# Float32 Gram products ahead of the bf16 ones, and the query product behind q and k

## The edit

On TensorE a half's Gram products are split into the float32 ones (`gram_main`) and the bf16 ones (`gram_last`). The first half's bf16 products move behind the second half's float32 products, so that the four bf16 products of a tile are adjacent. The query product moves from behind the Gram products to behind the q and k products. On ScalarE the eviction of bank 0 moves from ahead of the eviction of the transposed norm (`xnt`) to behind it.

```diff
@@ ScalarE
                     act.activation(x1t[:, slot, :], xt_ps_t, ACT.Copy).then_inc(xt_done, 1)
-                    if on(2):
-                        act.wait_ge(vs_ps, i - 1)
-                    act.wait_ge(g_ps, 2 * i + 1)
-                    act.activation(g_sb[:, slot, 0:2, :], gram_bank[0][...], ACT.Copy).then_inc(g_done, 1)
                 if on(5):
...
                     act.activation(xnt[:, s, :], xnt_ps_t, ACT.Identity, bias=W("beta"), scale=W("gamma")).then_inc(xnt_done, 1)
                 if on(0):
+                    if on(2):
+                        act.wait_ge(vs_ps, i - 1)
+                    act.wait_ge(g_ps, 2 * i + 1)
+                    act.activation(g_sb[:, slot, 0:2, :], gram_bank[0][...], ACT.Copy).then_inc(g_done, 1)
                     act.wait_ge(g_ps, 2 * i + 2)
                     act.activation(g_sb[:, slot, 2:4, :], gram_bank[1][...], ACT.Copy).then_inc(g_done, 1)
@@ TensorE
-                def gram(half):
+                def gram_main(half):
                     pair = [(2 * half + n, gram_bank[half][:, n * GW:(n + 1) * GW]) for n in range(2)]
                     for n, (b, o) in enumerate(pair):
                         mm(o, c_sb[:, slot, b, 0, 0:D], c_sb[:, slot, b, 0, :], start=n == 0, stop=False)
                         mm(o, c_sb[:, slot, b, 1, 0:D], c_sb[:, slot, b, 1, :], start=False, stop=False)
+
+                def gram_last(half):
+                    pair = [(2 * half + n, gram_bank[half][:, n * GW:(n + 1) * GW]) for n in range(2)]
                     for n, (b, o) in enumerate(pair):
                         last = mm(o, clw[:, slot, b, 0:D], clm[:, slot, b, :], start=False, stop=n == 1)
                     last.then_inc(g_ps, 1)
...
-                    gram(0)
+                    gram_main(0)
...
                 if on(0):
-                    gram(1)
-                    pe.wait_ge(xt_done, j + 1)
-                    pe.wait_ge(g_done, 2 * j + 1)
-                    mm(qt_ps_t, W("xwq"), x1t[:, slot, :], start=True, stop=True).then_inc(qt_ps, 1)
+                    gram_main(1)
+                    gram_last(0)
+                    gram_last(1)
                 if on(5):
                     pe.wait_ge(xnt_done, j - 4)
                     mm(q_ps_t, W("awq"), xnt[:, other, :], start=True, stop=True)
                     mm(k_ps_t, W("awk"), xnt[:, other, :], start=True, stop=True).then_inc(qk_ps, 1)
+                if on(0):
+                    pe.wait_ge(xt_done, j + 1)
+                    pe.wait_ge(g_done, 2 * j + 1)
+                    mm(qt_ps_t, W("xwq"), x1t[:, slot, :], start=True, stop=True).then_inc(qt_ps, 1)
```

More of the change, by code:

```diff
@@ L513, in cross @@
                     act.activation(x1t[:, slot, :], xt_ps_t, ACT.Copy).then_inc(xt_done, 1)
-                    if on(2):
-                        act.wait_ge(vs_ps, i - 1)
-                    act.wait_ge(g_ps, 2 * i + 1)
-                    act.activation(g_sb[:, slot, 0:2, :], gram_bank[0][:, 0:2 * GW].rearrange("p (b n) -> p b n", b=2), ACT.Copy).then_inc(g_done, 1)
                 if on(5):
@@ L525, in cross @@
                 if on(0):
+                    if on(2):
+                        act.wait_ge(vs_ps, i - 1)
+                    act.wait_ge(g_ps, 2 * i + 1)
+                    act.activation(g_sb[:, slot, 0:2, :], gram_bank[0][:, 0:2 * GW].rearrange("p (b n) -> p b n", b=2), ACT.Copy).then_inc(g_done, 1)
                     act.wait_ge(g_ps, 2 * i + 2)
```

## What the kernel has to compute

```python
x = x + cross(layernorm(x), ctx, ctx)   # x: 128 x 32 x 128, ctx: 128 x 257 x 128, float32
x = x + self_attn(layernorm(x))         # relative positions, softmax, 16 heads of 8
x = x + ffn(layernorm(x))               # 8 routed experts, top 2, and 2 shared ones

def cross(q, k, v):                     # no softmax: the scores are used as they are
    Q, K, V = heads(q @ wq.T + bq), heads(k @ wk.T + bk), heads(v @ wv.T + bv)
    score = einsum('bhqd,bhkd->bhqk', Q, K) / dk
    out = einsum('bhqk,bhkd->bhqd', score, V)
    return layernorm(q + join(out) @ wo.T + bo)
```

## Baseline

| | before |
|---|---|
| time, median of 3 runs | 461.91 us |
| time of the profiled execution | 462.44 us |
| span of the profiled execution | 460.7 us |
| TensorE matmul busy | 430.3 us, 93% |
| TensorE weight load busy | 336.3 us, 73% |
| VectorE busy | 353.5 us, 77% |
| GpSimd busy | 244.9 us, 53% |
| ScalarE busy | 218.8 us, 47% |
| granted TensorE clock, mean | 0.97 |
| TensorE's share of the chain that ended last | 87% |

### Its profile

The page is one execution under the profiler, slowest core; times in us unless marked ns, Lnnn a source line. Parts: engine busy times, 40 slices in busy tenths (PEclk is TensorE's granted clock), DMA queues, the critical chain, the costliest instruction groups (busy, mean ns, idle before and its releaser), DMA issues.

```text
span 460.7 us, 18885 instructions
## 1 busy us (share of the span) xinstructions
PE 430.3 (93%) x7202; PEld 336.3 (73%) x7202; DVE 353.5 (77%) x1457; ACT 218.8 (47%) x613; POOL 244.9 (53%) x465
## 2 busy tenths in 40 slices
PE   7899999999999999998889888886899999999996
PEld 7888999988888888885445556654477677677674
DVE  6787888876677767766556678874699999999994
ACT  1123444444454444544467767765244344444442
POOL 6756666666655566545556577772333344443331
PEclk9899999999999999998589999999799999999999
DMA  5986333355434669352336554200000000000000
GB/s 148 252 230 185 99 98 98 97 140 160 127 108 142 166 194 262 105 140 67 93 123 175 153 160 121 70 5 1 0 14 17 19 19 17 18 19 12 20 19 23
DMA packets 50409, 45.09 MB, mean 98 GB/s; under 512 B 3792, under 2 KB 42384, under 8 KB 50192
## 3 DMA queue, kind: packets, MB, share of 16 engines
q1 hardware_dynamic: 49920, 43.79, 33.4%
q10 hardware_dynamic: 400, 0.10, 0.1%
HBM read 31.19 MB, written 10.58 MB: 91 GB/s over the span
## 4 chain that ended last, share of the span: by engine, by line
PE 87%; DVE 4%; issue 3%; ACT 2%; DMA 2%; POOL 0%; SPq 0%; ACTq 0%; DVEq 0%; POOLq 0%
PE psum L1065 8%; PE psum L1054 6%; PE psum L1055 6%; PE psum L938 6%; PE psum L867 6%; PE psum L868 6%; PE psum L969 5%; PE psum L990 4%; PE psum L1009 4%; PE psum L1043 4%; PE psum L1051 3%; PE psum L934 3%; PE psum L1015 3%; PE psum L918 3%; PE psum L949 3%
## 5 line engine op out<-in xcount | busy, mean ns | idle before, releaser
L482 POOL TENSOR_TENSOR arena<-arena,half 128x1 f32<-128x1 f32 x32 | 17.5, 548 | 83.5 <-DVE arena L832 83.5
L867 PE MATMUL psum<-arena 128*128 128x129 f32 x256 | 49.9, 276 | 0.6 <-DMA arena<-piece_scratch 0.6
L868 PE MATMUL psum<-arena 128*128 128x129 f32 x256 | 49.5, 274 | 0.0
L726 DVE SCALAR_TENSOR_TENSOR arena<-row_sb,arena,psum 128x128 f32<-128x128 f32 x128 | 36.8, 381 | 15.8 <-PE psum L938 15.7
L474 POOL TENSOR_TENSOR arena<-arena 128x512 f32<-128x512 f32 x32 | 33.5, 1047 | 27.3 <-issue 12.5
L426 POOL TENSOR_TENSOR arena<-arena,half 128x1 f32<-128x1 f32 x32 | 17.5, 548 | 50.6 <-DVE arena L685 50.6
L505 ACT ACTIVATE pos_st<-psum 128x512 f32<-128x512 f32 x32 | 19.1, 597 | 51.8 <-PE psum L969 51.8
L1065 PE MATMUL psum<-w_sb,arena 128*128 128x128 f32 x320 | 41.1, 275 | 1.7 <-ACT arena L585 1.7
L867 PEld LDWEIGHTS psum<-arena 128*128 128x128 f32 x256 | 40.3, 197 | 1.0 <-DMA arena<-piece_scratch 1.0
L1065 PEld LDWEIGHTS psum<-w_sb,arena 128*128 128x128 f32 x320 | 38.4, 192 | 2.9 <-ACT arena L585 2.2
L868 PEld LDWEIGHTS psum<-arena 128*128 128x128 f32 x256 | 38.7, 191 | 0.0
(11 more groups left out here) (149 smaller groups left out, 1231.0 us busy)
## 6 DMA issues: line engine op xcount, KB each, us to landing
arena<-in_ctx_main SPq DMA_DIRECT2D x32, 512.0 KB
pos_scratch<-pos_st SPq DMA_DIRECT2D x32, 256.0 KB, 3.4
pos_sb<-pos_scratch SPq DMA_DIRECT2D x64, 128.0 KB, 2.9
k_blk<-k_all SPq DMA_DIRECT2D x64, 32.0 KB
out_x<-x_all SPq DMA_DIRECT2D x32, 64.0 KB, 1.5
pos_sb<-in_mask SPq DMA_DIRECT2D x1, 1028.0 KB, 5.3
arena<-piece_scratch SPq DMA_DIRECT2D x64, 9.1 KB
w_sb<-in_weights SPq DMA_DIRECT2D x1, 964.0 KB, 6.9
```

The costliest lines, as they stand in the source:

```text
L726: dve.scalar_tensor_tensor(t_sb[:, slot, b, :], ROW("xbv"), g_sb[:, slot, b, D:GW], t_bank[:, b * D:(b + 1) * D], ALU.mult, ALU.add).then_ ...
L867: mm(o, c_sb[:, slot, b, 0, 0:D], c_sb[:, slot, b, 0, :], start=n == 0, stop=False)
L868: mm(o, c_sb[:, slot, b, 1, 0:D], c_sb[:, slot, b, 1, :], start=False, stop=False)
```

## Timing with the edit

The edit cost 2.1% of the run time.

| | before | after |
|---|---|---|
| time, median of 4 runs | 461.87 us (461.58 to 462.28) | 471.61 us (471.43 to 472.84) |
| ratio to before, 95% interval | | 1.0211 (1.0198 to 1.0225) |
| span of the profiled execution | 460.7 us | 469.6 us |
| TensorE matmul busy | 430.3 us | 436.7 us |
| VectorE busy | 353.5 us | 353.5 us |

The account below looks back on a forecast made before the run. The prediction took TensorE to bound the kernel where the change acts. Its sum was 461.9 + 2.7 (27 tiles) + 1.3 (five first tiles) = 465.9 us; it predicted 465.6 us, range 462.0 to 468.2 us.

Parts of the forecast that it names:

- every wait is added to the span: In a steady tile TensorE has almost no idle time, so whatever it waits lengthens the span, once per tile.
- the query product's wait for bank 0's eviction: The query product writes part of Gram bank 0, so TensorE waits until its later eviction frees it near 155.62 us.
- the stall at 0.1 us in each of the 27 tiles with q and k: TensorE's wait left over after q and k in steady tiles: about 0.1 us each, 2.7 us in all.
- The end of the eviction: ScalarE takes up bank 0 0.10 us after the bf16 pair's end, needs 0.39 us, and frees it near 155.62 us.
- The hand-over to TensorE: After bank 0's eviction ends, TensorE resumes some 0.05 us later, by estimate.
- The q and k products were given 0.44 us: Now ahead of the query product, q and k fill the wait from 155.09 us to 155.53 us.
- the five first tiles: No q and k to fill the wait: some 0.5 us each, half of 2.5 us counted because of load waits, 1.3 us.
- a gain of 0.05 us per tile from one return fewer from bf16 to float32: In 32 tiles 1.6 us, giving 460.3 us were the wait hidden; chance of faster by over 0.2%: 0.12.

## Looking back

### Why the prediction was wrong

The changed kernel took 471.61 us against 461.87 us, ratio 1.0211 (1.0198 to 1.0225). The main cause is a new wait of TensorE, the engine that sets the time: the query product shares a PSUM bank with the first half's Gram matrices and may start only when ScalarE has evicted them. With their last products moved to the end of the Gram work, that eviction ends, at 155.43 us in a steady tile, after the q and k products have been issued, and the query's weight load comes 0.25 us late. Shown by three runs: with the query product in another bank, and thus without this wait, the same order took 463.1 us and the steady period fell from 6.65 to 6.40 us; with only the first half's bf16 pair put back it took 461.9 us; with the query product back ahead of q and k, which uncovers the wait, it took 483.5 us. The kernel before took 461.3 us beside these three. The 1.85 us by which the same order without the wait stays above that are not this wait; the kernel before with its query product in the other bank took 463.0 us as well, for a reason that stays open.

The direction was forecast rightly, slower, but the loss was sized at 3.7 us (465.6 us) and measured 9.7 us, and 471.61 us lies above the stated range (462.0 to 468.2 us).

Point by point:

- The prediction said that TensorE bounds these tiles and every wait is added to the span. Right: it lost 0.26 us a tile on average, and the span grew by 8.9 us, of which 6.86 us came in the 26 periods from tile 5 to tile 31 and 1.67 us before them.
- It said that the query product's wait for bank 0's eviction is the mechanism, in every tile. Right.
- It sized the stall at 0.1 us in each of the 27 tiles with q and k, 2.7 us. This is the step that failed: it measured 6.86 us over the 26 periods from tile 5 to tile 31, 0.26 us each. The stall is a small difference of two longer times, the end of the eviction with its hand-over, less the end of q and k, so each small error counts whole.
  - Its own figures give 155.67 - 155.53 = 0.14 us. Rounded to 0.1 us, that dropped 1.1 us; unrounded, the sum is 467.0 us, still short by 4.6 us.
  - The end of the eviction was placed well: 0.76 us behind the start of the four bf16 products, forecast 155.62 - 154.85 = 0.77 us.
  - The hand-over to TensorE was put at 0.05 us. It is 0.11 us to the weight load and 0.14 us to the product (the eviction ends at 155.43 us, load at 155.54, product at 155.57 us). The 0.05 us is what the kernel before shows from the end of the query's eviction (34.69 us) to the r product's load (34.74 us), rows below.
  - Both values come back in the changed kernel, 0.11 us behind bank 0's eviction and 0.05 us behind the query's. Why they differ is open.
  - The q and k products were given 0.44 us. Behind the bf16 products, q took 0.28 us in place of 0.22 us, so they covered 0.50 us. With this and the longer hand-over the time lost ahead of the query product is 0.17 us.
  - Behind the query product 0.08 us more are lost, a term that the prediction put at nothing: 0.39 us from it to the value products, against 0.31 us where it did not wait. The wait holds its weight load too, which otherwise begins under the product ahead of it. Counted from load to load the stall is 0.25 us: the load's turn would have come at 155.07 + 0.22 = 155.29 us, and it came at 155.54 us.
- It took the five first tiles, with no q and k to cover, at 1.3 us, half of 5 x 0.5 us, the rest lost in waits for loads. Measured: 1.67 us at the start of tile 5, close by luck, as a larger loss per tile and a lead before tile 2 offset each other. At the start of tile 2 the changed kernel was 0.33 us ahead (25.31 against 25.64 us), and the three periods from there to tile 5 lost 2.00 us. The one from tile 3 to tile 4 grew from 5.24 to 6.03 us, 0.79 us in place of 0.5 us: the query product began 0.91 us behind the start of the bf16 products, and 0.24 us behind it with the bank of its own, so the wait is 0.67 us; the other 0.12 us are lost around the output product.
- It named as a rival a gain of 0.05 us per tile from one return fewer from bf16 to float32. This did not show. The product behind the four bf16 ones took 0.28 us to the next (154.90 to 155.18 us), and 0.27 us before. In a steady tile the pair that was moved away had been followed by a transpose, which took 0.11 us with the pair ahead of it (153.74 to 153.85 us) and without (153.44 to 153.55 us), so there was nothing to save. The steady period without the wait is 6.40 us with two changes from bf16 to float32 in a tile, or with one.

The two rows of the kernel before that give the 0.05 us, in a tile without q and k:

```profile
34.32 0.37 ACT L531 ACTIVATE arena<-psum,cols 128x128 f32<-128x128 f32 x1
34.74 0.30 PEld L934 LDWEIGHTS psum<-arena,bk_heads 128*128 128x128 f32 x2 [0.43 <-ACT arena L531]
```

The Trainium skill, "Perfetto Trace Analysis", section "DVE / Act Engine Instruction", says that the reported end is the moment at which the semaphore update is pushed, and that it becomes visible to other engines only later. The trace agrees: 0.11 us pass between the end of bank 0's eviction and the weight load that waited for it, and 0.05 us behind the query's eviction. Its section "Tensor Engine Instruction" says that a matmul's reported end is estimated from its size. The trace agrees here too: the k product's row is 0.39 us long whether its successor starts 0.22 us or 0.39 us behind it. In the changed kernel it ends at 155.57 us, just where the query product begins, and so hides the 0.17 us hole that the weight-load row shows.

The Trainium skill, "PSUM — Partial Sum Buffer", section "The four PSUM rules", says that the first product of an accumulation clears the written-marks, which decide whether a later product adds or overwrites, of the whole bank for the quadrants it writes, and that only these marks are cleared, not the data. So it bears on the order within bank 0, where the query product may not come between Gram products, and does not explain the wait for the eviction. No run here tried the query product ahead of the Gram sums' end, or its start without the wait; what the runs show is that a bank of its own, guarded by a wait that cost nothing in the steady tiles, takes the stall away.

### What to carry to other kernels

When products are regrouped by type, look at which accumulation closes later, who evicts it and what waits for that eviction: a result that shares a PSUM bank with the accumulation inherits its lateness. A cover of independent products has to last until eviction and hand-over are done. Count it between weight loads and not between products, as the wait holds the load too: here the load could go 0.87 us after the start of the four bf16 products (0.76 us to the end of the eviction, 0.11 us of hand-over), and its turn came at 0.62 us, so q and k fell short by 0.25 us. Take the hand-over from the same pair of engines and, where the trace has it, from the same kind of eviction: here two kinds differed by a factor of two. Do not round such a difference before multiplying it, since on the engine that sets the time a quarter of a microsecond in each of 27 tiles is 6.8 us of 462.

### What the runs showed of the hardware

- A wait of TensorE costs more than the gap ahead of the waiting product: 0.17 us ahead of it and 0.08 us behind it. The wait holds the product's weight load, which otherwise began 0.11 us ahead of the product and now 0.03 us; from load to load the whole 0.25 us stand in one place.
- From the end of a ScalarE eviction to the weight load that waited for it 0.11 us passed where it was the 128x258 eviction of bank 0, and 0.05 us where it was the 128x128 eviction of the query. Why is open.
- Four bf16 products in a row (128 x 129, each with its own weights) are issued in 0.23 us, 0.06 us each, just as two pairs are (0.12 us each pair): in the later tiles their adjacency gained and cost nothing that the period shows.
- A busy row can hide a hole: no idle time is shown on the matmul rows of the steady tile, where TensorE stood 0.17 us. The distance between starts and the weight-load rows show it.
